# Reordering products, sums and low parts on VectorE and GpSimd in the spectral stage of an audio-tower block

**Profile.** How to read it: one execution, slowest core, us unless ns; L and a number is a source line. 1 busy time by engine, 2 the same in 40 slices (tenths; PEclk the granted TensorE clock), 3 DMA queues, 4 the chain that set the end, 5 groups by cost and what they waited for, 6 DMA issues and landing times.

```text
span 171.0 us, 2581 instructions; the slowest of 8 cores (170.5 to 171.0 us)
## 1 busy us (share of the span) xinstructions
PE 160.9 (94%) x818; PEld 131.3 (77%) x818; DVE 134.7 (79%) x267; ACT 124.9 (73%) x226; POOL 75.5 (44%) x74
## 2 busy tenths in 40 slices
PE   7799999999987999999999999899999999999981
PEld 7346888989975688988876878678888878888870
DVE  7999989899999998474693855969887686676783
ACT  3556359999987456686883878677888888888840
POOL 7406700466578665600187084443034222443193
PEclk9999999999999999999999999999999999999998
DMA  5899940099216789543840000000005740000001
GB/s 64 288 273 243 229 126 30 6 244 296 58 14 108 123 169 285 84 83 58 253 171 0 0 0 2 0 0 0 4 4 83 257 197 4 2 0 0 0 0 59
DMA packets 4703, 16.31 MB, mean 95 GB/s; under 512 B 605, under 2 KB 1117, under 8 KB 4434
## 3 DMA queue, kind: packets, MB, share of 16 engines
q1 hardware_dynamic: 3538, 11.54, 24.0%
q0 software_dynamic: 1152, 4.62, 14.6%
HBM read 15.62 MB, written 0.54 MB: 94 GB/s over the span
## 4 chain that ended last, share of the span: by engine, by line
PE 70%; DVE 14%; issue 5%; DMA 4%; POOL 3%; ACT 2%; SPq 0%; DVEq 0%; POOLq 0%; ACTq 0%
PE ps L759 8%; PE ps L763 8%; PE ps L760 7%; PE ps L808 7%; PE ps L781 7%; PE ps L782 7%; DMA xt<-x_t 4%; PE ps L453 2%; PE ps L626 2%; PE ps L455 2%; PE ps L454 2%; PE ps L627 2%; PE ps L628 2%; PE ps L460 2%; DVE ys L1262 2%
## 5 line engine op out<-in xcount | busy, mean ns | idle before, releaser
L1438 DVE TENSOR_TENSOR hid_lo<-hid,hid_hi 128x496 fp32r<-128x496 f32 x63 | 47.7, 760 | 24.0 <-ACT hid_hi L1038 23.6
L1032 ACT ACTIVATE hid<-ps,start_sb 128x496 f32<-128x496 f32 x64 | 43.3, 676 | 18.4 <-PE ps L763 15.9
L435 POOL TENSOR_TENSOR h<-h,scaled 128x496 f32<-128x496 f32 x15 | 25.5, 1699 | 58.3 <-DVE scaled L1396 58.3
L1038 ACT ACTIVATE hid_hi<-hid 128x496 fp32r<-128x496 f32 x63 | 38.4, 610 | 0.0
L759 PE MATMUL ps<-hl,w_hi 128*128 128x496 f32 x64 | 26.3, 411 | 0.0
L781 PE MATMUL ps<-hid_hi,w_hi 128*128 128x496 f32 (+1 forms) x68 | 25.5, 375 | 0.0
L782 PE MATMUL ps<-hid_hi,w_lo 128*128 128x496 f32 (+1 forms) x68 | 25.4, 374 | 0.0
L763 PE MATMUL ps<-hl,w_hi 128*128 128x496 f32 x64 | 24.8, 388 | 0.0
L760 PE MATMUL ps<-hl,w_lo 128*128 128x496 f32 x64 | 24.7, 387 | 0.0
L808 PE MATMUL ps<-hid_lo,w_hi 128*128 128x496 f32 x60 | 23.4, 390 | 0.6 <-DVE hid_lo L1438 0.6
L626 PE MATMUL ps<-inv_hl,y_hi 124*128 124x248 f32 x48 | 14.5, 302 | 1.8 <-POOL y_lo L398 1.8
(11 more groups left out here) (209 smaller groups left out, 331.5 us busy)
## 6 DMA issues: line engine op xcount, KB each, us to landing
cb<-comb_dram SPq DMA_DIRECT2D x8, 496.0 KB, 8.2
w_lo<-w POOLq DMA_DIRECT2D x6, 512.0 KB, 6.2
w_raw<-w SPq DMA_DIRECT2D x4, 512.0 KB, 19.3
w_raw<-w SPq DMA_DIRECT2D x2, 1024.0 KB, 9.6
inv_hl<-inv_parts POOLq DMA_DIRECT2D x1, 961.0 KB, 8.0
xt<-x_t SPq DMA_DIRECT2D x2, 375.0 KB, 6.5
out_t<-h SPq DMA_DIRECT2D x2, 248.0 KB, 5.4
lag_table<-lag_dft SPq DMA_DIRECT2D x1, 480.5 KB
```

The lines of the kernel that those rows point to most:

```text
L435: pool.tensor_tensor(h2[t][:], h2[t][:], scaled[e % 2][:], ALU.add).then_inc(added, 1)
L1032: act.activation(hid[j % NH][:], bank[k % 2][:, 0:TOK], ACT.Relu, bias=col(C_B1 + k)).then_inc(hid_r, 1)
L1038: act.activation(hid_hi[j % NR][:], hid[j % NH][:], ACT.Copy).then_inc(hid_h, 1)
L1438: dve.tensor_tensor(hid_lo[k % NR][:], hid[j % NH][:], hid_hi[k % NR][:].bitcast(F32), ALU.subtract).then_inc(hid_l, 1)
```

**Old kernel.**

| what | before |
|---|---|
| time, median of 3 runs | 173.5 us |
| profiled execution, its own time | 172.72 us |
| span of the profile, slowest core | 171.0 us |
| PE busy | 160.9 us (94%) |
| DVE busy | 134.7 us (79%) |
| ACT busy | 124.9 us (73%) |
| POOL busy | 75.5 us (44%) |
| granted TensorE clock, the 8 cores | 0.994 to 0.999 |

**Reference program.**

```python
h = tok(x)                                   # (32, 248, 128)
# gated unit, on layernorm(h)
u = silu(xn @ Wu.T + bu)                     # (.., 384)
v = silu(xn @ Wv.T + bv)
y = rfft(v, m) * rfft(a, m)                  # a: filter from a small net, the same for all sequences
h = h + (u * irfft(y, m)[:, :n]) @ Wo.T + bo
# experts, on layernorm(h): softmax gate, top 2 of 8, relu(x W1 + b1) W2 + b2
h = h + ffn(layernorm(h))
```

**Patch.** Four product buffers instead of three, the fourth in memory that the experts use later. VectorE now makes a sequence's four products first and the two sums after them. The low parts of `yc` for sequences 0 and 1 are made by VectorE (`first_low`) instead of GpSimd. GpSimd waits for a later step of VectorE ahead of three of its low parts. ScalarE rounds `yc` and `ys` of sequence 0 one or two steps earlier in its order. All four products and all three gatings of t = 0 now stand ahead of the sums of sequence 2, and the fourth product of sequence 3 stands ahead of its sums.

```diff
@@ -86,8 +86,8 @@
         raw.close()
         inv_hl = sb("inv_hl", [HALF, MF, 2 * LO], F32R)
         yc, ys = sb("yc", [HALF, 2, CH]), sb("ys", [HALF, 2, CH])
-        PR = 3
-        pr = [sb(f"pr{r}", [HALF, 2, CH]) for r in range(PR)]
+        PR = 4
+        pr = [sb(f"pr{r}", [HALF, 2, CH]) for r in range(PR - 1)]
         y_hi = [sb("y_hi0", [HALF, MF, CH], F32R)]
         y_lo = [sb("y_lo0", [HALF, MF, CH], F32R)]
 
@@ -167,6 +167,7 @@
         uv_lo = mb("uv_lo", [P, UV], F32R)
         fwd_hl = mb("fwd_hl", [HALF, 2, 2 * FREQ], F32R)
         hl1 = [mb(f"hl1{t}", [P, 2, TOK], F32R) for t in range(T)]
+        pr.append(mb("pr3", [HALF, 2, CH]))
         mid.close()
 
 
@@ -407,17 +408,18 @@
             pool.dma_start(inv_hl[:], inv_parts).then_inc(inv_in, 16)
             low_eo(1)
             low_w1(0)
-            low_y(0, 0)
+            pool.wait_ge(eo_done, 6)
             low_y(0, 1)
             low_eo(2)
-            low_y(1, 0)
             low_w1(1)
+            pool.wait_ge(eo_done, 8)
             low_y(1, 1)
             low_eo(3)
             low_w1(2)
+            pool.wait_ge(ys_done, 3)
             low_y(2, 0)
+            low_y(2, 1)
             low_w2(0)
-            low_y(2, 1)
             low_w1(3)
             low_y(3, 0)
             low_w2(1)
@@ -994,12 +996,12 @@
 
             u_silu(0)
             u_silu(1)
+            y_high(0, 0)
             u_silu(2)
-            y_high(0, 0)
             u_silu(3)
+            y_high(0, 1)
             u_silu(4)
             u_silu(5)
-            y_high(0, 1)
             eo_high(2)
             act.preload_act_table_set("natural_log_exp_and_others")
             w1_high(2)
@@ -1263,11 +1265,20 @@
                                   ).then_inc((yc_done, ys_done)[k], 1)
 
             def products(b):
-                product_even(b, 0)
-                product_even(b, 1)
+                for k in range(2):
+                    product_even(b, k)
                 for k in range(2):
                     product_odd(b, k)
+
+            def sums(b):
+                for k in range(2):
                     product_sum(b, k)
+
+            def first_low(b):
+
+                dve.wait_ge(yhi_done, 2 * b + 1)
+                dve.tensor_tensor(y_lo[b][:, 0:2], yc[:], y_hi[b][:, 0:2].bitcast(F32), ALU.subtract
+                                  ).then_inc(ylo_done, 1)
 
             def gated(t, c):
                 dve.wait_ge(inv_mm, MC * (NB * t + NB - 1) + c + 1)
@@ -1365,25 +1376,21 @@
             norm_lo(1)
             even_odd(1)
             products(0)
+            sums(0)
+            first_low(0)
             even_odd(2)
             products(1)
+            sums(1)
+            first_low(1)
             even_odd(3)
-            product_even(2, 0)
-            product_even(2, 1)
-            product_odd(2, 0)
-            for c in range(MC - 1):
+            products(2)
+            for c in range(MC):
                 gated(0, c)
-            product_sum(2, 0)
-            gated(0, MC - 1)
-            product_odd(2, 1)
-            product_sum(2, 1)
+            sums(2)
             prep_h2(0)
-            product_even(3, 0)
-            product_even(3, 1)
-            product_odd(3, 0)
+            products(3)
             product_sum(3, 0)
             prep_rstd(0)
-            product_odd(3, 1)
             prep_xn(0)
             product_sum(3, 1)
             prep_lo(0)
```

**Forecast.** The prediction took TensorE to set the end, through when the centring starts. Gains of 1.0, 0.8 and some 0.9 us were put together at 2.7 us, less 0.3 us, net 2.4 us: 171.1 us, between 170.0 and 172.6 us.

**Outcome.** Run time went down by 1.4%.

The changed kernel takes 171.17 us, the median of 8 runs, against 173.51 us for the kernel before; the ratio is 0.9859 with a 95% interval of 0.9811 to 0.9907. It is faster by 2.3 us, inside the predicted range of 170.0 to 172.6 us and next to the predicted 171.1 us. In single executions the cores of one die run slower whatever the kernel; the medians hold every execution, while the ratio and its interval leave those out. The profiled execution took 170.91 us.

The account below looks back on a forecast made before the run.

Parts of the forecast that it names:

- TensorE sets the end: From the centring at 60.22 us on, waits stay almost wholly on TensorE; the change is worth how much earlier centring starts.
- two waits of TensorE: Middle stage: for GpSimd's low part before the second half of inverse 1, and for VectorE's h before the centring.
- Term (a): Sequence 1: ScalarE's 0.70 us idle goes, start about 0.3 us earlier; second half of inverse 1 moves 1.0 us ahead.
- Term (b): Before forward 3: third gating no longer behind the 0.95 us sum, some 0.2 us of it hidden; 0.8 us gained.
- Term (c): Before centring: forward 3 not waiting for its last product, sum ahead of h 2.17 to 0.95 us; some 0.9 us counts.
- Term (d): Sequence 2: GpSimd starts yc's low part only behind the ys sum, so inverse 2 may wait about 0.3 us.
- The way to the other side: VectorE waits for ScalarE's rounding, GpSimd for VectorE; products of sequences 1 and 2 slip, 174.3 us; chance of slower 0.07.

**Why the prediction was right, and which of its terms were not.**

**The main cause.** A VectorE operation with both inputs in SBUF stands still while GpSimd finishes a subtraction of two SBUF operands that began first. Before, GpSimd's subtractions of 1.84 us fell beside VectorE's sums, which then took 1.63, 2.50 and 2.17 us instead of 0.95 us, and beside the pair of even and odd parts of v, which took 2.71 instead of 1.02 us; TensorE waited for what hung on them. The change makes the four products, which read PSUM and are not blocked, while GpSimd works, and the sums when it does not. TensorE's stretch from the second forward transform (forward 1) to the centring ahead of the experts fell from 20.34 to 18.18 us, and the time from 173.51 to 171.17 us. The number that shows it: in two kernels that differ only in one wait of GpSimd, the ys sum took 0.96 and 2.16 us, the stretch 18.30 and 19.06 us, and the time was 171.52 and 172.73 us. And the changed kernel with one more GpSimd subtraction beside the sums of sequence 1, all else alike, had a ys of 2.63 us, a stretch of 18.89 us and a time of 171.98 us.

**TensorE sets the end, and the gain is how much earlier the centring starts.** Right. From the centring to the end the cores took 110.58 us before and 110.45 us after (medians), so almost all the gain lies ahead of it. The prediction counted two waits of TensorE on the middle stage ahead of the centring; there were three, as TensorE also idled 0.51 us ahead of the first half of inverse 1. That one only comes ahead of the longer wait before the second half and changes no term.

**Term (a), the second half of inverse 1 comes 1.0 us earlier, because ScalarE's order then limits.** Right in mechanism: ScalarE now rounds ys with no idle before, right behind the weights of its order. It measured 1.26 us on core 7. The 0.70 us of idle went as predicted. The earlier start was sized at 0.3 us and was nearly twice that, because the even and odd parts ahead of ScalarE's work were no longer blocked either, and ScalarE came to them 0.83 us earlier (0.25 us of this is the earlier start of that core). The two new low parts on VectorE took 0.96 us each, as estimated.

**Term (b), the third gating no longer stands behind a sum and forward 3 gains 0.8 us.** Wrong; this is the step that failed. It gave 0.12 us. The projection that follows the gatings takes its operands as plain fp32, not split into high and low parts like the others, and needs about 0.83 us of TensorE for each of its three parts, 2.50 us in all. The rows of the kernel before, and the chain of waits of the changed kernel:

```profile
54.72 2.79 PE L640 MATMUL ps<-y_sb,wo_sb 128*128 128x496 f32 x6
...
55.69 0.67 DVE L1276 TENSOR_TENSOR y_sb<-ps,u 128x496 f32<-128x496 f32 x1
```

```profile
53.38 2.50 PE ps L642 x6
```

Before, the third gating ended at 55.69 + 0.67 = 56.36 us, just when TensorE was through with the first two parts, 54.72 + 2 x 0.83 = 56.38 us. So the delayed gating had cost almost nothing, and an earlier one could not bring the third part forward: from the projection's first matmul to forward 3 it was 2.24 us before and 2.11 us after. With sequence 2 put back into the old order it was again 2.24 us, and that cost the whole stretch 0.12 us. I had subtracted a wait of VectorE's without asking whether TensorE was still busy with the parts that it had.

**Term (c), h comes early enough that 0.9 us more is saved ahead of the centring.** Right in mechanism, 0.76 us measured. The half of it that said that forward 3 would no longer wait for its last product was empty: its four output banks start over 1.98 us before and 1.97 us after, so it had not waited. The ys sum, 0.95 instead of 2.17 us, did it all: with the old order of products and gatings but GpSimd still kept off that sum, the stretch from forward 3 to the centring stayed at 2.50 us.

**Term (d), 0.3 us lost because GpSimd waits for the ys sum.** It did not come. The ys sum had ended at 55.83 us and GpSimd began its low part at 56.08 us, released by ScalarE's rounding of yc, so the added wait held nothing up. TensorE's first matmul of inverse 2 follows the centring without idle, and the piece from the centring to the experts is 0.13 us shorter.

**The sum.** On core 7 the three pieces are 1.26 + 0.12 + 0.76 = 2.14 us, against 2.7 us that the prediction added up and 2.4 us net of (d). The time came out 0.07 us beside the forecast because 0.7 us too much in (b) and 0.1 us too much in (c) were made up by 0.3 us too little in (a), by the 0.3 us of (d) that was not lost, and by 0.1 us gained behind the centring, of which I had counted nothing. The forecast of the direction was sound; its closeness is partly luck.

**The way to the other side**, that the new waits between the engines would make sequences 1 and 2 slip and end at 174.3 us, did not happen. VectorE idled 0.15 us ahead of the first of its new low parts and not ahead of the second, and GpSimd's longest new wait (3.65 us) was time in which TensorE needed nothing of it.

**What the parts of the change are worth.** Up to the second half of inverse 1 the change gained 1.28 us (here all are medians of the cores). The two low parts on VectorE, alone in the kernel before, gave 0.52 us of it and left the time at 173.37 us, since the yc sum then fell beside another GpSimd subtraction and took 2.12 us. The changed kernel without them had 1.06 us of it and took 171.42 us. So there the greater part comes with the order of products and sums and the fourth buffer that it needs, through whom it puts beside GpSimd; the moved low parts add 0.2 us on top. Ahead of the centring it is enough that GpSimd stays off the ys sum of sequence 2, by the new order or, in the old one, by a wait: the kernel with the old order lost 1.2 us when that wait was taken out, 0.76 us ahead of the centring and 0.36 us behind it. ScalarE's earlier rounding of sequence 0 was not tried by itself, nor whether the fourth buffer could be spared.

**What to carry to other kernels.**

Where VectorE and GpSimd work side by side, sort VectorE's operations by where their inputs lie. Here those with one input in PSUM ran beside GpSimd at their usual length, and those with both in SBUF, if GpSimd had begun first, stood still until it ended. A VectorE instruction that takes longer than its twins of the same shape is the sign, and it ends the same short time after a GpSimd instruction each time. Holding GpSimd back by one wait can then pay: here one was worth 1.2 us of the time. And before a removed wait is counted as a gain, see whether the engine that waited still had work of its own in that time.

**What the runs showed of the hardware.**

- How long the block lasts is the same each time. In six places in four kernels the blocked sum ended 0.81 to 0.83 us after the GpSimd subtraction: the three slow sums of the kernel before (46.10 against 45.28 us, 49.72 against 48.89 us, 59.52 against 58.71 us), the yc with the low parts moved alone (47.85 against 47.03 us), the ys in the old order without GpSimd's wait (59.04 against 58.22 us), and the ys beside the added subtraction (48.41 against 47.59 us). Over all cores and kernels, 64 sums took more than 1.1 us, and every one ended within these bounds.
- It goes both ways, which I had not expected: the added GpSimd subtraction began 0.16 us behind a running yc sum, and it was GpSimd that stretched, to 2.51 us against 1.84 us for its others of that shape, while the sum kept 0.95 us. The Trainium skill, "SBUF — State Buffer", section "Who interferes with whom", says that the order of issue decides who blocks. The trace agrees: yc started at 44.92 us, GpSimd at 45.08 us.
- Taking the block off one instruction can put it on the next, and what that costs depends on which: with the two low parts of yc back on GpSimd the even and odd parts were blocked (2.66 us) and the stretch grew by 0.22 us, and with the added subtraction beside ys it grew by 0.71 us.
